# A graph-attention kernel: the normalisation of the sums moved to VectorE alone, in 7 parts, its stores on two queues

**Profiler page.** One profiled execution on the slowest core, in us unless ns is written; L12 is line 12 of the kernel. 1 busy time (PEld: TensorE's weight loads), 2 busy tenths in 40 slices (PEclk: granted clock), 3 DMA queues, 4 the chain that ended last, 5 costly groups with the idle time before them and its releaser, 6 DMA issues. The chain is left out here.

```text
span 5288.9 us, 133236 instructions
## 1 busy us (share of the span) xinstructions
PE 3759.7 (71%) x32600; PEld 2231.0 (42%) x32601; DVE 4161.4 (79%) x13296; ACT 2255.7 (43%) x4671; POOL 2957.6 (56%) x4304
## 2 busy tenths in 40 slices
PE   1357775777777777777877787787677777777276
PEld 1223333444444444444444444444444444444133
DVE  5667775888888888888888888888677777777677
ACT  1001113666666666666666666665122222222033
POOL 4522224777777777777777777777333333333444
PEclk9589997888888888888888888888899999999555
DMA  7643336444444444444444444443444444444454
GB/s 146 193 119 116 111 98 181 146 146 145 144 143 144 142 143 141 143 141 139 142 141 138 137 138 134 138 101 94 118 121 123 121 120 123 121 114 113 125 158 128
DMA packets 494872, 705.14 MB, mean 133 GB/s; under 512 B 154517, under 2 KB 410746, under 8 KB 494689
## 3 DMA queue, kind: packets, MB, share of 16 engines
q0 software_dynamic: 127232, 390.85, 25.4%
q1 hardware_dynamic: 362626, 308.64, 20.9%
q10 hardware_dynamic: 4956, 5.01, 0.3%
HBM read 510.06 MB, written 234.01 MB: 141 GB/s over the span
## 5 line engine op out<-in xcount | busy, mean ns | idle before, releaser
L1171 POOL DMA_INDIRECT back_rows<-rowb x976 | 1024.7, 1050 | 464.8 <-issue 333.9
L1161 POOL DMA_INDIRECT kvr<-node_rows,rowb x976 | 1074.9, 1101 | 337.7 <-issue 275.1
L1224 PE MATMUL e_ps<-table,hot_t 128*128 x1952 | 953.9, 593 | 267.0 <-ACT rowb L1327 206.4
L1327 ACT COPY rowb<-e_ps 128x446 f32<-128x446 f32 x976 | 493.0, 533 | 893.7 <-PE e_ps L1224 893.5
L1183 POOL COPY acc<-accq 128x57 f32 x976 | 263.7, 270 | 785.0 <-DVE accq L1506 665.4
L1247 PEld LDWEIGHTS tp_ps<-less_ident,tops 128*128 128x128 f32 x3904 | 506.9, 194 | 420.5 <-DVE tops L1469 305.2
L1234 PE MATMUL st_ps<-ident,masked 128*128 128x128 f32 x1952 | 376.8, 324 | 407.6 <-DVE masked L1407 398.2
L1239 PE MATMUL tp_ps<-masked,ident 128*128 128x512 f32 x976 | 642.0, 747 | 0.0
L1502 DVE SCALAR_TENSOR_TENSOR accq<-accq,keepf,av_ps 128x57 f32<-128x57 f32 x1952 | 507.4, 260 | 161.0 <-ACT keepf L1314 79.4
L1247 PE MATMUL tp_ps<-less_ident,tops 128*128 128x128 f32 x3904 | 544.6, 283 | 103.0 <-DVE tops L1469 103.0
L1460 DVE TENSOR_REDUCE tmax<-st_ps 128x4 f32<-128x512 f32 x488 | 337.6, 692 | 310.7 <-PE st_ps L1234 308.3
(11 more groups left out here) (268 smaller groups left out, 7320.4 us busy)
## 6 DMA issues: line engine op xcount, KB each, us to landing
rowb<-back_rows SPq DMA_DIRECT2D x976, 132.5 KB
acc_slots<-accq SPq DMA_DIRECT2D x244, 178.0 KB, 2.7
w<-weights_all SPq DMA_DIRECT2D x68, 479.0 KB
rT<-etime SPq DMA_DIRECT2D x976, 3.5 KB
kvr<-node_rows,rowb POOLq DMA_INDIRECT x976
back_rows<-rowb POOLq DMA_INDIRECT x976
table<-node_rows SPq DMA_DIRECT2D x2, 5463.5 KB, 29.9
w_both<-in_L_gnn_Wa_dram SPq DMA_DIRECT2D x19, 512.0 KB, 4.0
```

Source lines behind the costliest of these rows:

```text
L1161: nc.gpsimd.indirect_dma_start(kvr[j][:, tile, 0:ROWT], None, node_rows, bass.IndirectOffsetOnAxis(rowb[j][:, tile, ROWB - 1:ROWB].bitcast ...
L1171: nc.gpsimd.indirect_dma_start(back_rows, bass.IndirectOffsetOnAxis(rowb[j][:, tile, ROWB:ROWB + 1].bitcast(I32), 0), rowb[j][:, tile, VOF ...
L1224: nc.tensor.matmul(e_ps[tile % 2][:, 0:2 * PART], hot_t[j][:, tile, :], table[:, at(blocks[tile]), :].rearrange("p o k -> p (o k)"), start ...
L1327: nc.scalar.copy(rowb[j][:, tile, 0:ROWK].rearrange("p (c k) -> p c k", c=2)[:, :, 0:PART], e_ps[tile % 2][:, 0:2 * PART].rearrange("p (c ...
```

**Old kernel.**

| what | value |
|---|---|
| time, median of 3 runs | 5293.18 us (5287.95 to 5302.68) |
| the profiled execution's own time | 5290.95 us |
| its span | 5288.9 us |
| VectorE (DVE) busy | 4161.4 us, 79% |
| TensorE (PE) busy | 3759.7 us, 71% |
| GpSimd (POOL) busy | 2957.6 us, 56% |
| ScalarE (ACT) busy | 2255.7 us, 43% |
| last write of the attention loops to a first row gathered by `output` | about 4908 to 4996 us |

**Reference program.**

```python
att = seg_softmax(att, col, n)               # e / (sum of e over the target + 1e-16)
att_i = seg_softmax(att_i, row, n)
res = (v * att[:, :, None]).reshape(-1, H * DK)   # H = 4 heads
res = jnp.concatenate([res, e0], axis=1)                 # e0: embedding of the edge's time
res_i = jnp.concatenate([(v_i * att_i[:, :, None]).reshape(-1, H * DK), e0], axis=1)
agg = segment_sum(res, col, n) + segment_sum(res_i, row, n)
o = typed_linear(jnp.concatenate([agg, agg], axis=1), Wa, ba, node_type)
y = o + x                                    # then two layer norms, gamma and beta by node type
```

**Patch.** The work is cut into 7 parts instead of 4. VectorE does all of it: both scalings, the addition of the times and the addition of the accumulators. GpSimd has no work in this stage. The stores of heads 0 and 1 go on ScalarE's queue, behind the loads of the output weights; those of the times and of heads 2 and 3 stay on SyncE's, with the times ahead of the heads.

```diff
-        PARTS = 4
+        PARTS = 7
         cuts = [(NW * b // PARTS, NW * (b + 1) // PARTS) for b in range(PARTS)]
...
+        by_window = agg_table[:, 0:D].rearrange("(w t) c -> t w c", t=WIN)
+
+        def store_heads(eng, b, heads):
+            w0, w1 = cuts[b]
+            eng.wait_ge(agg_ready, b + 1)
+            for h in heads:
+                eng.dma_start(by_window[:, w0:w1, DK * h:DK * h + DK],
+                              acc0[WIN * h:WIN * h + WIN, w0:w1, 0:DK]).then_inc(agg_stored, 16)
...
             @block.scalar
...
+                for b in range(PARTS):
+                    store_heads(act, b, (0, 1))
                 act.wait_ge(w_out_in, 16 + 16 * KC)
...
             @block.vector
...
                 for b, (w0, w1) in enumerate(cuts):
                     scale(nc.vector, acc0, 0, w0, w1).then_inc(scaled_0, 1)
+                    scale(nc.vector, acc1, 1, w0, w1).then_inc(scaled_1, 1)
+                    nc.vector.tensor_tensor(time1[:, w0:w1, :], time1[:, w0:w1, :], acc0[0:WIN, w0:w1, HW:AW],
+                                            ALU.add).then_inc(time_ready, 1)
                     dve.wait_ge(scaled_0, b + 1)
                     dve.wait_ge(scaled_1, b + 1)
                     nc.vector.tensor_tensor(acc0[:, w0:w1, 0:DK], acc0[:, w0:w1, 0:DK], acc1[:, w0:w1, 0:DK],
                                             ALU.add).then_inc(agg_ready, 1)
 
-            @block.gpsimd
-            def _(pool):
-                pool.wait_ge(inverted, 3)
-                for b, (w0, w1) in enumerate(cuts):
-                    scale(nc.gpsimd, acc1, 1, w0, w1).then_inc(scaled_1, 1)
-                    nc.gpsimd.tensor_tensor(time1[:, w0:w1, :], time1[:, w0:w1, :], acc0[0:WIN, w0:w1, HW:AW],
-                                            ALU.add).then_inc(time_ready, 1)
-
             @block.sync
             def _(sp):
-                by_window = agg_table[:, 0:D].rearrange("(w t) c -> t w c", t=WIN)
                 for b, (w0, w1) in enumerate(cuts):
-                    sp.wait_ge(agg_ready, b + 1)
-                    for h in range(HEADS):
-                        sp.dma_start(by_window[:, w0:w1, DK * h:DK * h + DK],
-                                     acc0[WIN * h:WIN * h + WIN, w0:w1, 0:DK]).then_inc(agg_stored, 16)
                     sp.wait_ge(time_ready, b + 1)
                     sp.dma_start(by_window[:, w0:w1, KW:D], time1[:, w0:w1, :]).then_inc(agg_stored, 16)
+                    store_heads(sp, b, (2, 3))
                 sp.wait_ge(agg_stored, 16 * 5 * PARTS)
```

**Estimate beforehand.** Between attention and output loops the kernel was taken as bound by this stage, its last store landing at 4994.6 us; stores ending at 4972.5 save 22, taken as 21 for backlog: 5293.2 - 21 = 5272 us, range 5264 to 5281.

**Outcome.** New time over old: 0.9947, so faster.

The changed kernel takes 5265.17 us (median of 5 runs, 5260.26 to 5274.69) against 5293.18 us before (5 runs, 5287.95 to 5302.68): a ratio of 0.9947, 95% interval 0.993 to 0.9964, so 28 us less, with 19 to 37 us inside the interval. The profiled execution took 5261.74 us, its span is 5259.4 us.

A forecast was written before the change was run, and what follows sets the result against it.

The forecast's parts named there:

- VectorE's length: In the stage before the output loop: twelve quarter-size operations at 3.02 us plus time additions, 43 us, ending near 4963.5 us.
- The first store's lead: At the start of the stage's stores: a first seventh ready at 4926.6 us instead of 4946.9.
- The end: After VectorE's last addition: stores end one part and a landing later, 4963.5 + 9 = 4972.5 us.
- a backlog: At the end of the stores: a small one, for which 21 us of gain was taken instead of 22.
- The second queue: In the stores: if it adds no speed, 45 us of stores starting at 4934 end near 4979, gain 15 us.
- the stores would follow VectorE: In the stores: a seventh is 4.8 us of full DMA work against 6.2 us of VectorE, so they nearly follow.
- The gaps in the DMA engines' time: In the stores from about 4934 us: two queues should fill the gaps one leaves; transfers filled 68.2% before.
- the forecast's way to slower: In the stores: two queues of small packets hinder each other, 1.75 times 47.7 us, kernel 5309 us; slower 0.02.

**Why the prediction was right, and where it was off.**

The forecast was 5272 us, with 5264 to 5281 as the range; measured were 5265.17, just inside its lower end. It said that the output loop would start 21 us earlier; in the two profiles the stage is 24.5 us shorter, 52.8 instead of 77.4.

**The main cause of the gain is that GpSimd no longer works from SBUF beside VectorE.** With GpSimd's scalings and time additions moved to VectorE and nothing else changed, the stage fell from 77.4 to 58.8 us: 18.6 of the 24.5 us. Going on from there, 7 parts (with the times stored first) brought 3.0 us, and the second queue for the stores another 3.0, each read from one profile of each kernel.

**VectorE's length held.** The forecast put all of the work on VectorE at 43 us; its stream measured 42.8. Before, the two engines did not share the work, they took turns. Alone, VectorE's eight operations are 8 x 3.02 = 24.2 us and GpSimd's, at 4.78 and 3.23 us, 4 x 8.01 = 32.0; that makes 56.2, and the stream from VectorE's first scaling to its last addition lasted 55.0. The work that cost GpSimd 32.0 us costs VectorE 4 x 3.00 + 4 x 1.77 = 19.1. So an engine was taken away and the arithmetic ended 12 us earlier. The timeline of the kernel before, GpSimd's rows, shows the turns:

```profile
4920.48 7.61 POOL L1530 TENSOR_TENSOR acc<-acc,inv 128x2744 f32<-128x2744 f32 x1 [3.67 <-DVE inv L1548]
4928.05 3.24 POOL L1562 TENSOR_TENSOR time<-time,acc 32x1568 f32<-32x1568 f32 x1
4931.26 4.78 POOL L1530 TENSOR_TENSOR acc<-acc,inv 128x2744 f32<-128x2744 f32 x1
4936.00 3.23 POOL L1562 TENSOR_TENSOR time<-time,acc 32x1568 f32<-32x1568 f32 x1
4939.20 4.78 POOL L1530 TENSOR_TENSOR acc<-acc,inv 128x2744 f32<-128x2744 f32 x1
4943.95 6.02 POOL L1562 TENSOR_TENSOR time<-time,acc 32x1568 f32<-32x1568 f32 x1
```

VectorE's first addition started at 4928.20 and ended at 4946.85 us, 18.65 us for 3.02 of work: it got its turn only at about 4943.9, where GpSimd's 3.23 us operation grew to 6.02. The forecast saw the stretched addition beside a working GpSimd but not why. The experiment that settles it gave GpSimd additions on rows that nobody reads: VectorE's stream, which waited for none of them, grew from 42.8 to 71.4 us, in eight pieces of 4.5 or 2.6 us, one for each of GpSimd's additions. The Trainium skill (SBUF — State Buffer, "Who interferes with whom") states that a VectorE instruction with two inputs in SBUF contends with a GpSimd instruction that reads SBUF; the trace of the kernel before agrees, with 55.0 us for 56.2 us of work on two engines. A GpSimd at work alone did not do it: in the attention just ahead, a short VectorE addition with one of its inputs in PSUM and not in SBUF took 0.26 us beside a GpSimd copy from SBUF (at 4912.94 us of the kernel before), and the same addition took 0.25 us beside none (at 4704.43 us).

**The first store's lead held.** It was forecast 20.3 us earlier, counting the first part as ready at 4926.6 instead of 4946.9 us; measured from the start of the stage the first heads went out at 9.5 instead of 29.7 us, 20.2 earlier. In the kernel before, the one queue needed 47.7 us from its first store to the end, and that store could go out only when GpSimd had let VectorE through.

**The end was mis-sized.** The forecast took 9 us from VectorE's last addition to the end of the stores, and one more for a backlog. It was 6.75 us, and there was no backlog: in the run where GpSimd was kept busy on rows of its own, the stores came slowly and the queues were idle between parts, and the same distance was 6.65 us (5002.25 to 5008.90). Those 3.3 us are nearly all of the 3.5 between the forecast gain of 21 and the stage's 24.5. The other 3.5 us of the measured 28 come from no step of the forecast and lie within the runs' interval of 19 to 37; without them the time would have been 5268.7 us, well inside the range.

**The second queue was overrated.** The forecast gave one queue a gain of 15 us, because its 45 us of stores would begin only when the load of the output weights ended, and two queues 21. With the change but all stores on one queue the stage took 55.8 us, a gain of 21.6; the second queue is worth 3.0. Three things were wrong in that step.

- SyncE's stores did not wait for the weights: with one queue they went out from 4924.81 us on, beside the load, though slowly (0.52 of their 6.42 MB before 4935 us, where the load ended).
- The one queue was priced too slow. The other 5.90 MB took it 37.9 us to the output loop, 156 GB/s; the 47.7 us that it needed before held a stretch at 115 GB/s (4947 to 4961 us) in which it ran out of finished parts, and then one at 150. At 156 GB/s a seventh of the table takes 5.9 us, less than VectorE's 6.1 for making it, so one queue nearly keeps up. That the stores would follow VectorE came out as forecast, but with one queue too: it ended 9.7 us behind VectorE's last addition, the two 6.75 us.
- The gaps in the DMA engines' time were not free. With the second queue put into the kernel before, nothing else changed, the engines went from seven or eight tenths busy to nine, but the time of a packet from 16.9 to 20.8 ns and the rate only from 150 to 168 GB/s; that stage gained 4.6 us and the time moved by 0.06%, inside its interval. The stores did get faster, so the forecast's way to slower, two queues that stretch them to 1.75 times, did not come.

The Trainium skill (DMA: Bandwidth & Descriptors, "Queues, rings and completion order") says that SyncE's and ScalarE's queues have rings on the same 16 engines, which take turns between them; the longer packets agree with that.

In the changed kernel the stage is bound by VectorE: 3.25 us for the reciprocals, 42.8 us of operations without a gap, 6.75 us to land the last part.

**What to carry to other kernels.**

Before you give GpSimd a part of VectorE's element-wise work, look in the timeline for operations of one shape with two durations: if the long ones lie under GpSimd's and the sum of both engines' times alone equals the stretch, the split gains nothing, and it loses where GpSimd is the slower one for the same elements (4.78 against 3.02 us here). Move the work back and cut it finer so that the stores can start early, before you add a queue. To see whether a second queue will help, compare the time one queue takes for a part with the time the engine takes to make it (5.9 against 6.1 us here), and go by the bytes per us and not by the engines' busy share: with two queues packets took longer here.

**What the runs showed of the hardware.**

- A waiting engine did not always get its turn after one instruction of the other. VectorE's addition waited through the rest of one GpSimd instruction and three more in a row (4928.2 to 4943.9 us). The Trainium skill (SBUF — State Buffer, "SBUF: two separate sides") says that whoever starts first has the shared ports for the whole instruction; here VectorE's addition, begun at 4928.20 us, still let three pass that began later, at 4931.26, 4936.00 and 4939.20 us, and the measurement decides. Later in the same stage the two alternated. What decides the turn was not tried.
- With GpSimd busy on its own rows the turns were uneven the other way: from the second part on VectorE's addition and both scalings kept their 1.74 to 1.77 us, three in a row, and the wait fell on the time addition, which took 3.68 or 5.60 us instead of 1.07.
- Stores of packets of about 200 bytes took 20.8 ns a packet from two queues against 16.9 from one, with GpSimd at work in the stage. With VectorE alone, in 7 parts, it was 22.3 ns (4935 to 4959 us of the changed kernel) against 18.2 (4935 to 4963 us of the same with one queue).
